# Wider moving operands in gate products and one-hot placing products of a Perceiver with routed experts

**Trace summary.** The page is one execution under the profiler, slowest core; times in us unless marked ns, Lnnn a source line. Parts: engine busy times, 40 slices in busy tenths (PEclk is TensorE's granted clock), DMA queues, the critical chain, the costliest instruction groups (busy, mean ns, idle before and its releaser), DMA issues. The chain is left out here.

```text
span 3109.3 us, 102666 instructions
## 1 busy us (share of the span) xinstructions
PE 2512.4 (81%) x30014; PEld 1987.5 (64%) x30015; DVE 2181.0 (70%) x7908; ACT 1837.4 (59%) x5857; POOL 1778.5 (57%) x1942
## 2 busy tenths in 40 slices
PE   4964789489999879888999982489669999979571
PEld 2843777367777678766777751477547777758551
DVE  5978522478888868727888887642279999979525
ACT  3841244279999733348999975124358888857220
POOL 1822377457777654026777762047547777748271
PEclk9975699799999989899999996579889999999585
DMA  2002355411111130003333310135534544500132
GB/s 103 3 1 108 96 154 152 116 41 39 41 39 41 29 130 0 0 1 79 79 79 78 78 43 1 65 108 155 145 86 115 115 117 114 115 4 3 55 106 67
DMA packets 195908, 225.55 MB, mean 73 GB/s; under 512 B 24899, under 2 KB 166211, under 8 KB 194724
## 3 DMA queue, kind: packets, MB, share of 16 engines
q1 hardware_dynamic: 183076, 197.57, 24.2%
q0 software_dynamic: 12672, 25.98, 3.1%
HBM read 201.69 MB, written 21.76 MB: 72 GB/s over the span
## 5 line engine op out<-in xcount | busy, mean ns | idle before, releaser
L1774 POOL TENSOR_TENSOR sx<-sx,rs 128x1028 f32<-128x1028 f32 x384 | 731.9, 1906 | 283.0 <-DVE rs L1922 282.8
L1867 ACT ACTIVATE sx<-sx,nm 128x257 f32<-128x257 f32 x1536 | 771.4, 506 | 116.0 <-DVE nm L1910 115.5
L1910 DVE CUSTOM_DVE_ANT_0 sx<-bank,rows 128x257 f32<-128x257 f32 x1024 | 410.9, 421 | 52.3 <-PE bank L1857 48.0
L1577 ACT ACTIVATE hT<-bank,B 128x128 f32<-128x128 f32 x714 | 206.1, 368 | 278.8 <-PE bank L1545 274.9
L350 POOL TENSOR_TENSOR rstd<-var,nhalf 128x8 f32<-128x8 f32 x48 | 79.1, 1647 | 407.6 <-DVE var L381 407.6
L1867 ACT ACTIVATION_READ_ACCUMULATOR sx<-sx,nm 128x1 f32 x1536 | 290.3, 189 | 0.0
L1857 PE MATMUL bank<-kT,qb 32*128 32x257 f32 x3072 | 278.7, 428 | 0.0
L1929 DVE COPY pt<-bank 128x512 f32<-128x512 f32 x384 | 263.6, 686 | 1.8 <-PE bank L1792 1.6
L1811 PEld LDWEIGHTS bank<-W,ct 128*128 128x128 f32 x1536 | 218.4, 192 | 57.5 <-DVE nm L1910 22.5
L1792 PE MATMUL bank<-C,sx 128*128 128x128 f32 x1536 | 251.7, 286 | 2.7 <-POOL sx L1774 2.6
L1603 DVE TENSOR_TENSOR yb<-bank,b2s 128x128 f32<-128x128 f32 x159 | 46.4, 292 | 292.1 <-PE bank L1558 288.8
(11 more groups left out here) (383 smaller groups left out, 5700.0 us busy)
## 6 DMA issues: line engine op xcount, KB each, us to landing
ct<-in_ctxT SPq DMA_DIRECT2D x384, 128.5 KB
W<-in_L_w SPq DMA_DIRECT2D x159, 256.0 KB
rows<-rows_x SPq DMA_DIRECT2D x256, 128.5 KB
keep<-rows_keep SPq DMA_DIRECT2D x128, 128.5 KB
yg<-copy_outs SPq DMA_DIRECT2D x40, 256.0 KB
token_rows<-XN SPq DMA_DIRECT2D x24, 256.0 KB, 2.3
W<-in_L_w SPq DMA_DIRECT2D x1, 6144.0 KB, 16.9
W<-in_L_w SPq DMA_DIRECT2D x39, 128.0 KB
```

Source lines behind the costliest of these rows:

```text
L1774: pool.tensor_tensor(sx[:, j, :, 0:KEYS], sx[:, j, :, 0:KEYS], rs[:, j, :].unsqueeze(2).to_broadcast([P, 4, KEYS]), ALU.mult).then_inc(p_r ...
L1867: ins = act.activation(sx[:, j, h, 0:KEYS], sx[:, j, h, 0:KEYS], ACT.Exp, bias=nm[:, j, h:h + 1], scale=-1.0, accum_out=sm[:, j, h:h + 1])
L1910: dve.tensor_tensor_reduce(sx[:, j, h, 0:KEYS], B[h][:, 0:KEYS], add, -1.0, 3.0e38, ALU.add, ALU.min, nm[:, j, h:h + 1]).then_inc(s_summed ...
```

**Old kernel.**

| | before |
|---|---|
| Measured time, median | 3111.99 us |
| Profiled execution, span | 3109.3 us |
| TensorE busy | 2512.4 us (81%) |
| VectorE busy | 2181.0 us (70%) |
| Gate products, 1st expert layer (128x24) | 64 passes, 261.2 to 279.7 us |
| Gate products, 2nd (128x8) | 64 passes, 1944.6 to 1962.6 us |
| Gate products, 3rd (128x8) | 64 passes, 2893.1 to 2911.2 us |
| Placing products (128x87, 128x72, 128x39) | 128, 128, 64 passes, from 322.1, 2014.9 and 2928.7 us |

**Reference program.**

```python
h = x + attention / recurrence stages ...
# three expert layers: E = 24 (top 2, with gate bias), E = 8 (top 2, capacity), E = 8 (top 1)
n = layernorm(h)                       # 4096 tokens x 128
logits = n @ gate_w (+ gate_b)         # 4096 x E
weights, experts = top_k(softmax(logits), K)
y = sum_k weights_k * expert_{e_k}(n)  # two products and a gelu per expert
h = h + y                              # the last layer: layernorm(y) * gamma + beta first
```

**Modification.** Each gate product reads the E columns of the gate `wide` times in a row through a broadcast view (5 x 24 = 120 or 16 x 8 = 128 columns, fewer where the bank of 512 ends) and writes as many columns of PSUM. The copies beyond the tile's own columns land where later tiles of the same bank write their own logits. For that, the split of the tiles over the two banks moves from 16 and 16 to 20 (groups 0 to 4) and 12 (groups 5 to 7), so that each bank is written in rising order. In placing, `in_hi` has 128 columns; those beyond `blocks` are set to zero once, and the product covers all 128.

```diff
+GATE_TILES = 5 * GT
...
 for t in range(o * GT, (o + 1) * GT):
-    h, j = t // (TILES // 2), t % (TILES // 2)
-    pe.matmul(B[4 + h][:, j * E:(j + 1) * E], XNT[:, t * P:(t + 1) * P], gw, start=True, stop=True)
+    h, j = (0, t) if t < GATE_TILES else (1, t - GATE_TILES)
+    wide = min(P // E, 512 // E - j)
+    pe.matmul(B[4 + h][:, j * E:(j + wide) * E].rearrange("p (r e) -> p r e", e=E), XNT[:, t * P:(t + 1) * P],
+              gw.unsqueeze(1).to_broadcast([P, wide, E]), start=True, stop=True)
...
-            for h in range(2):
-                g = G[:, h * HT:(h + 1) * HT, 0:E]
-                lg = B[4 + h][:, 0:HT * E].rearrange("p (t e) -> p t e", t=HT)
+            for h, (t0, n) in enumerate(((0, GATE_TILES), (GATE_TILES, TILES - GATE_TILES))):
+                g = G[:, t0:t0 + n, 0:E]
+                lg = B[4 + h][:, 0:n * E].rearrange("p (t e) -> p t e", t=n)
...
-                in_lo, in_hi = sb2("in_lo", [P, 4, P]), sb2("in_hi", [P, 4, blocks])
+                in_lo, in_hi = sb2("in_lo", [P, 4, P]), sb2("in_hi", [P, 4, P])
...
-                        ins = pe.matmul(B[4][:, 0:blocks], in_lo[:, n % 4, :], in_hi[:, n % 4, :],
+                        ins = pe.matmul(B[4][:, 0:P], in_lo[:, n % 4, :], in_hi[:, n % 4, :],
...
+                    st_.count(dve.memset(in_hi[:, :, blocks:P], 0.0))
...
-                        dve.tensor_scalar(in_hi[:, n % 4, :], const("block_no")[:, 0:blocks], hi[:, k, t:t + 1], None, ALU.is_equal)\
+                        dve.tensor_scalar(in_hi[:, n % 4, 0:blocks], const("block_no")[:, 0:blocks], hi[:, k, t:t + 1], None, ALU.is_equal)\
```

More of the change, by code:

```diff
@@ L799, in read_logits @@
         def read_logits(st_, dve, G, E, bias, has_bias):
-            HT = TILES // 2
             if has_bias:
                 st_.link(dve.tensor_copy(bias[:], B[6][:, 0:E]))
-            for h in range(2):
-                g = G[:, h * HT:(h + 1) * HT, 0:E]
-                lg = B[4 + h][:, 0:HT * E].rearrange("p (t e) -> p t e", t=HT)
+            for h, (t0, n) in enumerate(((0, GATE_TILES), (GATE_TILES, TILES - GATE_TILES))):
+                g = G[:, t0:t0 + n, 0:E]
+                lg = B[4 + h][:, 0:n * E].rearrange("p (t e) -> p t e", t=n)
                 if has_bias:
-                    st_.count(dve.tensor_tensor(g, lg, bias[:].unsqueeze(1).to_broadcast([P, HT, E]), ALU.add))
+                    st_.count(dve.tensor_tensor(g, lg, bias[:].unsqueeze(1).to_broadcast([P, n, E]), ALU.add))
                 else:
```

**Effect.** The edit hardly moved the run time (-0.48%).

With the change the kernel takes 3097.18 us (median of 4 runs, 3095.82 to 3099.45) against 3111.79 us of the kernel before in runs on the same chip (4 runs, 3111.23 to 3112.34). The ratio is 0.9952, 95% interval 0.9938 to 0.9966: 14.6 us less. The forecast was 3098 us, with a range of 3091 to 3109.

What follows compares the result with a forecast made beforehand. It took TensorE at 1.2 GHz to set the pace in the gates. Savings of 4.3 to 6 us in each of layers two and three and 4 us in layer one, together 13 to 16 us, gave 3098 us, range 3091 to 3109.

Steps and rivals of the forecast that it cites:

- Width costs nothing at the low clock: Gate products: at 1.2 GHz, sixteen passes take 3.45 us with 24 columns, 3.42 with 8; eight of 128 columns take 1.91.
- The way to the slower side: Gates: repeated view does not stream under next weight load, 192 passes take 0.33 us each, ending at 3135 us; slower: 0.04.
- Dense wide passes raise the clock in the gates: Gate products: dense 128-column passes bring TensorE from 1.2 to 2.4 GHz, as in the expert passes.
- Six to ten microseconds at the low clock first: Gates, layers two and three: after 6 to 10 us, half of the remaining 8.6 to 12 us goes, 4.3 to 6 each.
- Layer one gains 4 us: Layer-one gates: VectorE's last normalised group comes at 272.9 us, so they end about 275.5 instead of 279.7 us.
- Placing gains about 1 us and gives back 0.5 us in zero fills: Placing, three layers: faster TensorE gives perhaps 1 us, the 39-column last layer most; three zero fills cost about 0.5 us.
- 13 to 16 us together: Whole kernel: total saving expected from the gates of all three layers, before the small gain and cost in placing.

**Why the prediction was right.**

The main cause of the 14.6 us is TensorE's clock in the gate products. Before, 64 passes of 24 or 8 columns in each of three layers kept TensorE's records full for 18 us, yet the granted clock was 0.50 (1.2 GHz) and a pass took 0.21 us. With 120 or 128 columns the clock rose to 1.00 (2.4 GHz) within 1.5 to 4 us of the first wide pass, and a pass took 0.11 us (eight passes and four transposes in 1.33 us instead of 2.46). With the gates alone widened the kernel took 3099.0 us against 3114.2 (each time here stands against the kernel before on the same chip), with the placing products alone widened 3114.3 us, and with the tiles split over the banks as in the change but 24 or 8 columns 3112.8 us against 3111.2. With wide products for three of eight groups and narrow ones after them it took 3100.5 us (the gates of the second and third layer gained 6.0 and 7.3 us, those of the first nothing), and the narrow passes ran at the pace of the wide ones while the clock was up: the clock, not the width, shortens them.

The Trainium skill, page "TensorE: Matmul & The Clock Gate", Part 1, says that the default state is throttled and that activity releases it. The trace agrees for the wide passes. For the narrow ones the measurement decides: 18 us in which the profile shows TensorE as busy all the time, with 8 or 24 columns a pass, did not release it.

Point by point:

- *Width costs nothing at the low clock, since 128-column expert passes have the pace of the narrow gate passes.* Right: at 1.2 GHz eight gate passes and four transposes took 2.46 us narrow and 2.56 us wide, 4% more. The way to the slower side, 0.33 us a pass, did not come.
- *Dense wide passes raise the clock in the gates.* Right, by the row: 1.00 in 2889 to 2897 us, 0.50 there before.
- *Six to ten microseconds at the low clock first, so 4.3 to 6 us gained in each of layers two and three.* The size was off (and 18 us less 10 are 8 us, not 8.6, so the lower end should have been 4). The clock rose 1.5 us (layer three) to about 3 us (layer two) after the first wide pass, and the layers gained 7.0 and 6.5 us. The expert stage from which 6 to 10 us were taken waits for gathered rows between its passes (1.70 and 0.58 us before its second and third block in the kernel before), which the gate stretch does not; that this is the reason for the later rise there is not shown.
- *Layer one gains 4 us, limited by VectorE's last normalised group at 272.9 us.* The limit was the right one, the size not: 2.6 us. The step left out work that stands behind VectorE's last normalising, which ends at 272.7 us now. VectorE first copies the group before (0.68 us), and TensorE, which takes its work in program order, then has eight gate passes, four transposes and sixteen gate passes still to do, 3.5 us at 2.4 GHz. So the gates end at 276.9 us and not at 275.5. The clock also fell, to 0.51 for 3.5 us after a wait of 2.29 us, but in this kernel that cost nothing: the 28 passes behind VectorE's copy began 12.4 us after the first gate pass, and as late with the gates alone widened, where the clock had stayed high up to there. It costs where it meets those last passes: with the gates alone widened the last sixteen took 3.54 us instead of 2.10, and the layer gained 1.1 us. Without GpSimd's additions, beside which VectorE takes 4.4 us for four tiles instead of 1.1, there was no wait and no fall, and the stretch took 12.1 us instead of 15.9.
- *Placing gains about 1 us and gives back 0.5 us in zero fills.* Too low by a little: the traces show 0.1, 0.3 and 0.8 us with placing alone widened, 1.2 us with the fills included where 0.5 was forecast, and the times no difference (ratio 1.0000, 0.9991 to 1.0010). VectorE's 0.43 us for a pair of one-hot arrays sets the pace at either clock.
- *13 to 16 us together.* The traces give 16.1 us in the gates and 1.8 us in routing and placing, less 3.6 us lost in stretches of the same code; the measured gain is 14.6 us. That it lies so near the forecast is in part luck. Mis-sized terms, layers two and three too small by 1.4 and 1.9 us against the middle of their range and layer one too large by 1.4 us, partly cancelled, and the loss in the untouched stretches, which the forecast did not have, took back most of the rest.

What stays open: why the clock held under narrow passes in two layers and fell in the first, how few wide passes would do, and what costs the 3.6 us in the untouched stretches.

**What to carry to other kernels.**

Where TensorE looks fully busy but its granted clock reads 0.50, look at the columns a pass streams: passes of 8 or 24 columns ran at 1.2 GHz for 18 us on end, and repeating the operand up to 128 columns cost 4% a pass at the low clock, and with the clock up they took half the time. It pays only where no other engine sets the pace: the same widening in placing raised the clock and moved the time by nothing that could be measured, because VectorE built the operands in the time of two slow passes. Once TensorE is faster, look for the producer that it now waits for, and count the work that stands behind that producer in program order: in the first layer only the 28 passes behind VectorE's late copy could get shorter, and they did so only where the clock was up when they ran.

**What the runs showed of the hardware.**

- A busy share of 1.0 on TensorE for 16 us (80 passes in 16.00 us) did not raise the clock, while 120- and 128-column passes in the gates, at the same pace and the same share, did within 1.5 to 4 us.
- Once up, the clock stayed at 1.00 while 8-column passes between transposes kept coming, for some 4 to 5 us in one layer and to the end of the stretch in another.
- A wait of 1.60 us left the clock at 1.00 in the first layer with the gates alone widened; after waits of 1.99 us there and 2.29 us in the changed kernel it fell within 2 us.
- float32 passes of 8, 24, 120 and 128 columns have one pace within 4% at a given clock here, 0.21 us at 1.2 GHz and 0.11 us at 2.4 GHz (eight passes and four transposes: 2.46 us narrow and 2.56 wide at 1.2 GHz, 1.28 and 1.33 at 2.4 GHz).
- In the first placing, passes of 87 columns ran at 0.50 throughout, while with 128 columns the clock was up some 5.5 us after the first pass (0.90 from 328 to 329 us, first pass at 322.5), at the same 0.21 us a pass, which VectorE sets.
- VectorE's normalising of four 128x128 tiles took 1.11 us alone and 4.0 to 4.4 us while GpSimd added 128x512 arrays; with those additions taken out it was 1.11 us in the same place.
